# One-block vision tower: the order of query/key chunks, values and out products in the attention steps, and their PSUM banks

### Which function is being tuned?

```python
h = patches(x) @ W                                   # 64 x 36 tokens, width 256
n = layernorm(h)
Wdkv = n @ latent_w + latent_b                       # keys and values, 72 wide
q = einsum('btc,hcl->bhtl', n, Wd_w) + Wd_b          # 16 heads x 72
scores = einsum('bhtl,bsl->bhts', q, Wdkv) / sqrt(16), causal
y = einsum('bhts,bsl->bhtl', softmax(scores), Wdkv)
h = h + z(y) @ out_w + out_b                         # z: 1152 wide
n = layernorm(h)
g, u = bitlinear(n, w_gate), bitlinear(n, w_up)      # ternary weights
h = h + bitlinear(square(relu(g)) * u, w_down)
```

### What does the change do?

In a step all ten chunks now come first, over three banks (0, 1, 3) instead of two. The eight values follow, over three banks (6, 2, 4) instead of two, with the same parts of the second half's out products behind each. ScalarE and VectorE follow the same order: the exponential stands behind chunk 6 and the totals behind chunk 8, and all shares are kept behind the last values. Weight turns of the first step and the waits that guard the new banks move with it. In the last step the values use the three banks too, and the first gate projection waits for the low parts of y.

```diff
--- before.py
+++ after.py
@@ -607,9 +607,9 @@
             block = two.enter_context(nc.Block())
 
 
-            Y_BANKS = (6, 2)
-            Q_BANKS = (0, 3)
-            TERNARY_BANKS = ((6, 7), (4, 1), (6, 7))
+            Y_BANKS = (6, 2, 4)
+            Q_BANKS = (0, 1, 3)
+            TERNARY_BANKS = ((6, 7), (4, 2), (6, 7))
 
 
             LATE_OUTS = {-3: ((GROUPS - 2, 1, 0, 3 * LC),), -1: ((GROUPS - 2, 0, 0, 3 * LC),), 0: ((GROUPS - 1, 1, 0, 2 * LC),),
@@ -622,6 +622,8 @@
 
             OUT_BY_BLOCK = [2 * -(-(k + 1) * P * GROUPS // (BLOCKS * P)) for k in range(BLOCKS)]
             SCORES = 3 * (NJ * G + PAIRS)
+
+            EXP_BEHIND, TOTALS_BEHIND = 6, 8
 
             OUT_PARTS = (0, 2, 2, 2, 3, 4, 6, 8)
 
@@ -680,10 +682,10 @@
                 return q.rearrange("p (w r) -> p r w", w=GRID)
 
             def k_psum(c):
-                return ps[0:L, Q_BANKS[c % 2], 0:GT].rearrange("p (w i r) -> p i r w", w=GRID, i=G)
+                return ps[0:L, Q_BANKS[c % 3], 0:GT].rearrange("p (w i r) -> p i r w", w=GRID, i=G)
 
             def y_psum(i):
-                return ps[0:L, Y_BANKS[i % 2], :].rearrange("p (h t) -> p h t", h=H)
+                return ps[0:L, Y_BANKS[i % 3], :].rearrange("p (h t) -> p h t", h=H)
 
             def y_rest_psum():
                 return ps[0:L, 7, :].rearrange("p (h i t) -> p h i t", i=G, t=REST)
@@ -766,9 +768,9 @@
             def _(pe):
                 def q_chunk(g, c, after_out):
 
-                    if c >= 2:
-                        pe.wait_ge(q_lo, QN * g + c - 1)
-                    elif c == 1 and g >= 1:
+                    if c >= 3:
+                        pe.wait_ge(q_lo, QN * g + c - 2)
+                    elif c == 2 and g >= 1:
                         pe.wait_ge(masked, g)
                     elif c == 0 and after_out:
                         pe.wait_ge(out_kept, 2 * (g - 3))
@@ -783,7 +785,7 @@
                             else:
                                 w = (lat_hi if high_w else lat_lo)[:, kc, :]
                             tokens = xt[:, kc, :, bass.ds(g * (GT // GRID), GT // GRID)]
-                            mm = pe.matmul(ps[0:m, Q_BANKS[c % 2], 0:GT], w, tokens,
+                            mm = pe.matmul(ps[0:m, Q_BANKS[c % 3], 0:GT], w, tokens,
                                            start=(n == 0), stop=(n == 3 * KC - 1))
                             n += 1
                     mm.then_inc(q_psum, 1)
@@ -823,6 +825,9 @@
                         pe.wait_ge(*aT_kept(g, n - 2))
                     elif n == 0 and not early(g, 1):
                         pe.wait_ge(*aT_kept(g - 1, 2))
+                        pe.wait_ge(y_lo, G * g)
+                    elif n == 0:
+                        pe.wait_ge(wd_sum_kept, 1)
                     bank = ps[0:3 * TOK, 4 + n % 2, :].bitcast(F16)
                     tiles = [ap_rest[:, q, :, :].rearrange("p s k -> p (s k)") for q in range(PAIRS)] if n == 0 else \
                         [ap_rows[:, 2 * (n - 1) + b, j, 0:3 * TOK] for b in range(2) for j in range(NJ)]
@@ -842,10 +847,12 @@
                         pe.wait_ge(*aT_kept(g, n))
                     if i == 1:
                         pe.wait_ge(masked, g + (1 if last else 2))
-                    if i > 1 or not early(g, 1):
-                        pe.wait_ge(y_lo, G * g + i - 1)
+                    if i >= 3:
+                        pe.wait_ge(y_lo, G * g + i - 2)
+                    elif not early(g, 1):
+                        pe.wait_ge(y_lo, G * g)
                     b = i % 2
-                    pe.matmul(ps[0:L, Y_BANKS[b], :].rearrange("p (h j t) -> p j h t", j=NJ, t=T8), v[:, i, :],
+                    pe.matmul(ps[0:L, Y_BANKS[i % 3], :].rearrange("p (h j t) -> p j h t", j=NJ, t=T8), v[:, i, :],
                               aT[:, n, b * NJ * P:(b + 1) * NJ * P], start=True, stop=True)
                     pe.matmul(ps[0:L, 7, :].rearrange("p (h i t) -> p h i t", i=G, t=REST)[:, :, i, :], v[:, i, :],
                               aT[:, 0, (i // 2) * P + b * (P // 2):(i // 2) * P + (b + 1) * (P // 2)],
@@ -869,15 +876,16 @@
                     if i == 1:
                         if early(g, 1):
                             pe.wait_ge(ow_split, 3)
-                            pe.wait_ge(wd_sum_kept, 1)
                         else:
                             pe.wait_ge(out_kept, 2 * g - 1)
+                        if early(g, GROUPS - 3):
+                            pe.wait_ge(q_lo, QN * (g + 3) + 8)
                         pe.wait_ge(z_moved, 16 * LC * (g + 1))
                     for n in range(sum(OUT_PARTS[:i]), sum(OUT_PARTS[:i + 1])):
                         out_product(g, 1, n)
 
                 def out_first(g):
-                    pe.wait_ge(q_lo, QN * (g + 3) + LC)
+                    pe.wait_ge(q_lo, QN * (g + 3) + QN)
                     for n in range(3 * LC):
                         out_product(g, 0, n)
 
@@ -890,6 +898,8 @@
                     pe.wait_ge(w_clipped, n + 1)
                     if n == 0:
                         pe.wait_ge(mean_steps, 1)
+                    if n == 1:
+                        pe.wait_ge(masked, 1)
                     if n == 2:
                         pe.wait_ge(ffn_kept, 2)
                     for b in range(2):
@@ -906,7 +916,7 @@
                 def sum_down_weights():
                     pe.wait_ge(ffn_kept, 6)
                     for n in range(NI):
-                        mm = pe.matmul(ps[:, 1, 0:C], ones16[:, :], wdT[:, n, :], start=(n == 0), stop=(n == NI - 1))
+                        mm = pe.matmul(ps[:, 4, 0:C], ones16[:, :], wdT[:, n, :], start=(n == 0), stop=(n == NI - 1))
                     mm.then_inc(wd_summed, 1)
 
                 def project(t, banks, weights):
@@ -966,6 +976,7 @@
                         else:
                             pe.wait_ge(aT_act, 2 * GROUPS)
                             pe.wait_ge(aT_dve, GROUPS)
+                            pe.wait_ge(y_lo, G * GROUPS)
                         project(s + 3, GATE_BANK, wgT).then_inc(gate_psum, 1)
                     for part in LATE_OUTS.get(s, ()):
                         late_out(*part)
@@ -989,17 +1000,17 @@
                     q(0)
                     if has_values:
                         turn(g - 1, 2)
-                    q(1)
+                    for c in range(1, QN):
+                        q(c)
+                        if early(g, 1) and 2 <= c < 5:
+                            turn_ternary(c - 2)
+                        if c == 3:
+                            v_turn(g)
+                    if early(g, 1):
+                        sum_down_weights()
                     for i in range(G):
                         if has_values:
                             values(g - 1, i, False)
-                        if i == G - 1:
-                            v_turn(g)
-                        q(i + 2)
-                        if early(g, 1) and i < 3:
-                            turn_ternary(i)
-                        if early(g, 1) and i == 5:
-                            sum_down_weights()
                         if has_out:
                             out_second(g - 2, i)
                     if has_out:
@@ -1049,7 +1060,7 @@
                     if c < LC:
                         if c == 0 and not early(g, 1):
                             act.wait_ge(q_moved, 16 * LC * g)
-                        nc.scalar.activation(qp[:, c, 0, :].rearrange("p (r w) -> p r w", w=GRID), by_row(ps[:, Q_BANKS[c % 2], 0:GT]), ACT.Identity, bias=qbias[:, c:c + 1]).then_inc(q_hi, 1)
+                        nc.scalar.activation(qp[:, c, 0, :].rearrange("p (r w) -> p r w", w=GRID), by_row(ps[:, Q_BANKS[c % 3], 0:GT]), ACT.Identity, bias=qbias[:, c:c + 1]).then_inc(q_hi, 1)
                     else:
                         if not early(g, 1):
                             act.wait_ge(v_turned, g)
@@ -1159,23 +1170,20 @@
                     q(0)
                     if has_values:
                         aT_keep(g - 1, 2)
-                    q(1)
+                    for c in range(1, QN):
+                        q(c)
+                        if c == EXP_BEHIND:
+                            exp(g)
                     for i in range(G):
                         if has_values:
                             y_high(g - 1, i)
-                        if i == G - 1:
-                            share_high(g, (3, 4))
-                        q(i + 2)
                         if early(g, 1) and i >= G - 3:
                             third = i - (G - 3)
                             part = slice(third * LC // 3, (third + 1) * LC // 3)
                             nc.scalar.activation(ow_hi[:, part, :], ow[:, part, :], ACT.Identity, scale=shrink[:, 2:3]).then_inc(ow_hi_done, 1)
-                        if i == 2:
-                            exp(g)
-                        if i == 6:
-                            share_high(g, (0, 1, 2))
```

(21 more changed lines are left out.)

### Where does the old version spend its time?

The page is one execution under the profiler, slowest core; times in us unless marked ns, Lnnn a source line. Parts: engine busy times, 40 slices in busy tenths (PEclk is TensorE's granted clock), DMA queues, the critical chain, the costliest instruction groups (busy, mean ns, idle before and its releaser), DMA issues.

```text
span 401.7 us, 8352 instructions
## 1 busy us (share of the span) xinstructions
PE 315.3 (78%) x3035; PEld 240.4 (60%) x3035; DVE 305.9 (76%) x760; ACT 240.8 (60%) x430; POOL 128.3 (32%) x223
## 2 busy tenths in 40 slices
PE   0799979565965949998979979898676998666863
PEld 0699979443744728685756858666454665333432
DVE  2278987765877788887867878778859789999981
ACT  2264548637345673857647566683747677778762
POOL 0232323130320221302222021222224747887772
PEclk9999989968686795999998999998599999999998
DMA  8957800013120436446373463736160242334344
GB/s 301 359 143 266 286 2 0 0 35 101 38 83 16 97 90 170 122 129 162 94 165 99 130 163 97 180 90 172 19 178 34 104 55 65 80 78 111 87 118 118
DMA packets 69321, 46.60 MB, mean 116 GB/s; under 512 B 43680, under 2 KB 68512, under 8 KB 68768
## 3 DMA queue, kind: packets, MB, share of 16 engines
q1 hardware_dynamic: 68992, 45.97, 41.3%
q10 hardware_dynamic: 288, 0.10, 0.2%
HBM read 13.55 MB, written 2.36 MB: 40 GB/s over the span
## 4 chain that ended last, share of the span: by engine, by line
PE 22%; DVE 21%; ACT 11%; issue 9%; DMA 7%; SPq 7%; POOL 1%; ACTq 0%; POOLq 0%
PE ps L786 8%; SPq L729 6%; DMA z_memory<-y 4%; PE ps L864 3%; DVE hmax L1325 3%; DVE y L1306 3%; DVE qt_memory L1322 3%; PE ps L811 3%; PE ps L915 2%; DVE total L1273 2%; DMA qp<-qp 2%; ACT ap_rows L1142 2%; PE ps L848 2%; ACT qp L1052 2%; ACT e L1130 2%
## 5 line engine op out<-in xcount | busy, mean ns | idle before, releaser
L864 PE MATMUL ps<-z_memory,ow_hi 128*128 128x288 f16 x288 | 58.8, 293 | 1.5 <-DMA z_memory<-y 1.4
L1052 ACT ACTIVATE qp<-ps,qbias 128x288 f16<-128x288 f32 x72 | 36.2, 503 | 32.4 <-PE ps L786 32.0
L1495 POOL TENSOR_TENSOR e<-s,top 128x64 f32<-128x64 f32 (+4 forms) x40 | 18.6, 497 | 115.1 <-DVE top L1266 115.1
L1306 DVE TENSOR_TENSOR y<-ps,y 72x512 f16<-72x512 f32 x56 | 37.5, 674 | 19.4 <-ACT y L1071 19.3
L786 PE MATMUL ps<-xnT_hi,wq_hi 128*128 128x288 f16 x144 | 45.4, 316 | 6.0 <-DVE qp L1223 2.9
L1223 DVE SCALAR_TENSOR_TENSOR qp<-ps,qbias,qp 128x288 f16<-128x288 f32 x72 | 36.7, 509 | 12.5 <-ACT qp L1052 12.2
L786 PE MATMUL ps<-xnT_lo,wq_hi 128*128 128x288 f16 x144 | 45.1, 313 | 0.0
L786 PE MATMUL ps<-xnT_hi,wq_lo 128*128 128x288 f16 x144 | 44.7, 311 | 0.0
L1071 ACT CAST y<-ps 72x512 f16<-72x512 f32 x56 | 32.4, 578 | 16.5 <-DMA z_memory<-y 9.1
L864 PE MATMUL ps<-z_memory,ow_lo 128*128 128x288 f16 x144 | 42.1, 293 | 0.0
L1468 POOL TENSOR_TENSOR xnT_lo<-xnT_hi 128x1024 f32<-128x1024 f32 x18 | 34.1, 1894 | 20.8 <-ACT xnT_hi L1088 20.3
(11 more groups left out here) (175 smaller groups left out, 843.2 us busy)
## 6 DMA issues: line engine op xcount, KB each, us to landing
qT_memory<-qp SPq DMA_DIRECT2D x72, 144.0 KB
z_memory<-y SPq DMA_DIRECT2D x63, 144.0 KB
xr<-in_x_dram SPq DMA_DIRECT2D x2, 2304.0 KB, 11.5
xr<-in_x_dram SPq DMA_DIRECT2D x2, 1152.0 KB, 8.6
out_dram<-h SPq DMA_DIRECT2D x18, 128.0 KB, 2.0
z_memory<-qT_memory SPq DMA_DIRECT2D x9, 144.0 KB
wd<-in_L_attn_Wd_w_dram SPq DMA_DIRECT2D x2, 576.0 KB
z_memory<-in_L_attn_out_w_dram SPq DMA_DIRECT2D x9, 128.0 KB
```

The costliest lines, as they stand in the source:

```text
L864: mm = pe.matmul(ps[:, out_bank(g, m), 0:GT], w[:, c, m * P:(m + 1) * P], z[:, g % 2, c, part, :], start=(n == 0), stop=(n == 3 * LC - 1))
L1052: nc.scalar.activation(qp[:, c, 0, :].rearrange("p (r w) -> p r w", w=GRID), by_row(ps[:, Q_BANKS[c % 2], 0:GT]), ACT.Identity, bias=qbias ...
L1306: dve.tensor_tensor(y_of(g)[:, :, 1, i * TOK:i * TOK + NJ * T8], y_psum(i), y_of(g)[:, :, 0, i * TOK:i * TOK + NJ * T8], ALU.subtract).the ...
```

### What were the times without the change?

| | before |
|---|---|
| median of 3 runs, us | 403.47 (401.37 to 405.42) |
| profiled execution, us | 403.51 |
| its span, us | 401.7 |
| TensorE matmul busy, us | 315.3 (78%) |
| VectorE busy, us | 305.9 (76%) |
| ScalarE busy, us | 240.8 (60%) |
| GpSimd busy, us | 128.3 (32%) |

### What did the forecast say?

The prediction took the steps as bound by a loop, not one engine: from 24.5 to 22.3 us, 2.2 us in each of six steps, 13 us, less about 1 us for the first gate projection, giving 391.5 us, range 384 to 399.

### What happened to the run time?

Change in run time: -0.38%.

| | before | after |
|---|---|---|
| median of 20 runs, us | 403.57 (401.37 to 405.46) | 401.95 (400.63 to 404.91) |
| profiled execution, us | 403.51 | 400.80 |
| its span, us | 401.7 | 399.0 |
| TensorE matmul busy, us | 315.3 | 310.1 |
| VectorE busy, us | 305.9 | 307.3 |

The ratio after to before is 0.9962, with a 95% interval of 0.9947 to 0.9977: 0.4% faster, 1.5 us, where 12 us were forecast.

A forecast was written before the change was run, and what follows sets the result against it.

The forecast's parts named there:

- The wait for the z transfer goes: In the steps, ScalarE's 3.20 us wait for the z DMAs ends, and TensorE's 2.6 us idle in three waits falls away.
- A step of 24.5 us before: Mean step length of the kernel before, from the same point of four steps; the changed step was set against it.
- 0.7 us of new waits a step: In the denser value run, VectorE's 0.6 to 0.7 us per low part paces three banks, adding 0.7 us a step.
- The slow stretch falls away: In the step, the stretch with matmuls 0.24 us apart, estimated at 1.8 us, falls away.
- The softmax comes later, but still ends ahead of the turns of its shares: In the steps, exponential and totals start somewhat later but still end ahead of the turns; no cost was given.
- The first gate projection, now behind y's low parts, gives back 1 us: At the first gate projection, waiting for y's low parts gives back about 1 us of the gain.
- The rival at 409 us: Steps: more half clock from value-run waits, late shares delaying turns; 3 us a step lost, 409 us; slower by over 1%: 0.06.

### Why was the prediction wrong?

The main cause: the new order did take the old waits away, but it brought two costs that took back what it gave. One is a wait of 1.81 us in every full step, ahead of the fourth value, with more stretches at half clock behind it; with 13 of the later out products dealt into it, and nothing else changed, the kernel took 392.7 us instead of 401.95. The other is in the first step, where the softmax totals came 3.1 us later, counted from the first scores, and pushed GpSimd's work beside VectorE's copies; with the exponential and the totals put earlier in that step alone the kernel took 396.7 us. With both put right it took 386.9 us, 15.1 us under the changed kernel and 17.0 us under the 403.9 us of the kernel before in that comparison. Neither edit was tried in the kernel before, so it isn't shown that all of the 15.1 us is owed to the new order.

**The wait for the z transfer goes: right.** Before, ScalarE stood 9.1 us in all for the transfer of z, in four waits of up to 3.2 us; after, it never did. Neither did TensorE, whose waits for the low parts of chunks went too.

**A step of 24.5 us before: mis-sized.** That mean came from four points spaced around the one step of 25.9 us, in which TensorE had both a wait of 1.25 us for z and a stretch at half clock. All six steps, from 130.81 to 275.27, have a mean of 24.1 us, and the three at a granted clock of 1.00 take 23.5 to 23.9. The sum took one costly step as the pattern.

**0.7 us of new waits a step: the step that failed first.** I let VectorE set the pace of the three banks with 0.6 to 0.7 us for each low part, and took that for all of the new wait. I left out what stands ahead of the first low part in VectorE's order: totals (1.20 us for five), reciprocal (0.38) and the key chunk (0.41). TensorE starts a value in each of the three banks within 0.75 us and then waits 1.81 us. In the steps at full clock it had idled 2.1 to 2.3 us (length less busy time) and now idled 1.81 us, so the new wait took the place of most of the old ones. Such a step took 22.6 us, 1.1 us under before, where 22.3 us against 24.5 were forecast. Once 15 out products stood behind the third value, the wait was 0.21 us and the step 21.4 us. Moving the totals behind the fifth low part instead took half of the wait away (0.93 us left) and gave 396.5 us.

**The slow stretch falls away: wrong, and the larger part of the miss in the steps.** Before, three of five full steps read a granted clock of 1.00; after, one did. The others held time at the lower of the two levels (1.2 of 2.4 GHz), and a step with one took 24.3 us instead of 22.6. In the step from 225.08 the order of events was: idle up to 237.33, some 1.3 us of values and out products at full clock, then half clock to 242. On average a full step took 1.7 us more than one at full clock (24.3 against 22.6 us), where it had been 0.5 us (24.2 against 23.7) and the sum put it at nothing; by the wait and the rest a step at full clock missed its 22.3 us by only 0.3. That made the five full steps 0.6 us longer in all, although a step at full clock was 1.1 us shorter. In the three traces that keep the 1.81 us wait (the change itself, with the earlier totals, and with two banks ahead of the first step), 13 of 15 full steps were below 1.00; with the wait filled 6 of 10 were, and in the old order of the steps 5 of 10 (the kernel before, and with three banks ahead of its first step). All twelve stretches at half clock that began in those 13 steps began within 1.4 us behind the wait. It isn't shown that the wait alone brings the clock down: with it filled, the clock fell at about 198.4 us, just behind the scores and a turn, and TensorE hadn't idled there.

**The softmax comes later, but still ends ahead of the turns of its shares: wrong in the first step.** Elsewhere it holds; in no full step did TensorE wait for the shares by more than 0.2 us. In the first step there are no values, and the late totals put GpSimd's products with the reciprocals beside VectorE's split of the output weights and its copies of q. They took 8.14 us instead of 2.08, ScalarE waited 7.12 us for them, and the first turn 3.78 us. The denser chunks gained there what this took: 31.8 us before and after, and 27.1 us once the exponential and the totals came earlier. The second product alone lasted 5.42 us, from 117.89 to 123.31, and the run of VectorE's split and copies lasted from 118.03 to 123.05. This agrees in kind with the Trainium skill, "SBUF — State Buffer", section "Who interferes with whom": GpSimd and VectorE share a pair of ports under an exclusive lock, which VectorE takes with copies in a two-port mode, or, against a reading GpSimd, with two inputs in SBUF, and while one holds it the other is blocked. Copies and operations with two SBUF inputs both stand in that stretch; in which mode the copies ran no row shows, and no run parts the two or shows why the product lasted through a whole run of instructions. A GpSimd span is rough, but ScalarE, which waited for the products until 124.77, bears this one out.

**The first gate projection, now behind y's low parts, gives back 1 us: 0.59 us, and of no weight.** So long it waited for them. From the end of the last full step to the end the kernel took 125.4 us, 1.1 us less than before.

**The group ahead of the steps: left out of the sum.** The ten chunks ahead of the first step also went over three banks and took 1.4 us less up to the first scores. This alone in the kernel before gave 400.8 us against 403.4, ratio 0.9929 (0.9901 to 0.9957), no less than the whole change. But the changed kernel without it was no slower, 401.9 us, so its gain can't be added to that of the steps. Why the two don't add is open. In the traces of the changed kernel with and without it, 1.4 us were gained ahead of the scores, 0.6 us of that lost in the step behind the first and 0.3 us in the five full steps.

**The rival at 409 us, with more half clock and with shares that hold the turns back.** Its first part came true. Its second happened in the first step alone. Together they ate most of the gain and did not reach 409 us.

### What carries over to other kernels?

When producers are put in a dense run, look at what the consumer does first: the run waits for everything that stands ahead of the first eviction, not for the eviction's own pace, and independent work of the producer belongs exactly into that wait. Size a pipelined step from all of its repetitions, parted by granted clock, and not from the one with the clearest waits. Trace the first, unfilled step by itself: an order that is harmless in the full ones can put GpSimd beside VectorE's copies there.

### What did the runs show of the hardware?

- In the step from 225.08 of the changed kernel the clock stood at half from about 238.6 to 242.0 us, and the step took 1.7 us longer than one at full clock (24.28 against 22.62 us). With the wait filled, full steps alternated between 21.4 us at 1.00 and 22.9 us at 0.93.
- Half-clock stretches followed an idle time of only 1.81 us, in an engine that was busy for 92% of a step (20.81 of 22.62 us). They also came with no such idle: with the wait filled (0.21 us) one began at about 198.4 us, where TensorE was busy throughout.
- GpSimd's products took four times as long (8.14 against 2.08 us) beside VectorE's float16 copies and operations on two SBUF operands, and 2.08 us in every full step, where VectorE works mostly on PSUM.
